# Eight experts' second matmul issued in two halves, and a reordered first phase of the adaptive convolution, in a four-layer network kernel

## What was changed

In `layer01`, `down` computes half of a chunk (two of the four tiles, 8 matmuls) per call and is called at two places, u % 4 == 3 and u % 4 == 1; `fy_ready` counts halves; a half waits until the adds of the half before it are done. The adds of expert e stand at u = 4e + 4 and 4e + 6, before at 4e + 6 and 4e + 7. In phase 1 of `layer2_conv`, DVE's order changes to moments 0, moments 1, normalise 0, and then normalise c + 1, moments c + 2; PE's becomes turn c, squeeze c - 1, sum c; the squeezes of a pair of chunks go to `f0` and `f1` in turn; the waits for the layer's weights move.

```diff
@@ -739,7 +739,7 @@
                     norm_f.normalise(ve, c, k, tile_of(core, c), lambda i: fxn[:, i, :], fxn_ready)
 
                 def add_experts(c, k, e, h):
-                    ve.wait_ge(fy_ready, E * c + e + 1)
+                    ve.wait_ge(fy_ready, 2 * E * c + 2 * e + h + 1)
                     if e == 0:
                         have(ve, "yb", c, 1)
                     else:
@@ -767,11 +767,10 @@
                             flow_in(c + 1, 0)
                         if u == 22 and has(c, 3):
                             router.route(ve, c + 3, 1 - k, logits, logits_ready, [0])
-                        if u == 2 and has(c, 1):
-                            add_experts(c + 1, 1 - k, E - 1, 0)
-                            add_experts(c + 1, 1 - k, E - 1, 1)
-                        if u >= 6 and u % 4 >= 2 and has(c, 2):
-                            add_experts(c + 2, k, u // 4 - 1, u % 4 - 2)
+                        if u in (0, 2) and has(c, 1):
+                            add_experts(c + 1, 1 - k, E - 1, u // 2)
+                        if u >= 4 and u % 2 == 0 and has(c, 2):
+                            add_experts(c + 2, k, u // 4 - 1, u % 4 // 2)
                         if u == 3 and has(c):
                             make_over(c, 1)
                         if u == 3 and has(c, 1):
@@ -1058,10 +1057,10 @@
                     nc.tensor.matmul(h_bank[:], w["l0f_w1"][:, e, f * P:(f + 1) * P], fxc[:, k, :], start=True, stop=True
                                      ).then_inc(h_ready, 1)
 
-                def down(c, e):
+                def down(c, e, h):
                     pe.wait_ge(hidden_ready, TILES * c + FT * e + FT)
-                    wait_reuse(pe, added, CT * (E * c + e))
-                    for i in range(CT):
+                    wait_reuse(pe, added, CT * (E * c + e) + 2 * h)
+                    for i in (2 * h, 2 * h + 1):
                         for f in range(FT):
                             mm = nc.tensor.matmul(fy_bank[:, i * P:(i + 1) * P], hidden[:, (FT * e + f) % 4, i * P:(i + 1) * P],
                                                   w["l0f_w2"][:, e, f, :], start=(f == 0), stop=(f == FT - 1))
@@ -1079,7 +1078,7 @@
                         if u == 0 and has(c):
                             project_dt(c, k, 1)
                         if u == 1 and has(c, 1):
-                            down(c + 1, E - 1)
+                            down(c + 1, E - 1, 1)
                         if u in (2, 8, 19) and has(c):
                             project_bc(c, k, {2: 1, 8: 2, 19: 3}[u], 0)
                         if u in (3, 9) and has(c):
@@ -1116,8 +1115,10 @@
                             up(c + 2, k, u // 2 + 1)
                         if u == 30 and has(c, 3):
                             up(c + 3, 1 - k, 0)
+                        if u % 4 == 3 and has(c, 2):
+                            down(c + 2, u // 4, 0)
                         if u % 4 == 1 and u > 1 and has(c, 2):
-                            down(c + 2, u // 4 - 1)
+                            down(c + 2, u // 4 - 1, 1)
 
                 loop_of_steps(pe, step)
 
@@ -1362,6 +1363,7 @@
             def _(pool):
                 core.clear_last_layer()
                 nc.gpsimd.memset(f[:], 0.0).then_inc(edge_zero, 1)
+                core.wait_weights(pool, "l2c")
 
                 def step(c, k, more):
                     if more:
@@ -1376,8 +1378,6 @@
 
             @block.vector
             def _(ve):
-                core.wait_weights(ve, "l2c")
-
                 def moments(c, k):
                     norm.moments_of(ve, c, k, tile_of(core, c))
 
@@ -1387,15 +1387,17 @@
 
                 def first():
                     moments(0, 0)
+                    moments(1, 1)
                     normalise(0, 0)
 
-                def step(c, k, more):
-                    if more:
-                        moments(c + 1, 1 - k)
+                def step(c, k):
+                    if has(c, 1):
                         normalise(c + 1, 1 - k)
-
-                steps(ve, first, step)
-
+                    if has(c, 2):
+                        moments(c + 2, k)
+
+                steps_ahead(ve, first, step)
+                core.wait_weights(ve, "l2c")
 
                 own = [0]
 
@@ -1479,14 +1481,16 @@
                     nc.scalar.activation(xc[:, k, :], turn[:], ACT.Copy).then_inc(xc_ready, 1)
 
                 def pair(it):
-                    for k in range(2):
-                        columns(2 * it + k, k)
                     act.wait_ge(f_ready, it + 1)
                     nc.scalar.activation(f[:, it, EDGE:EDGE + SIDE, EDGE:EDGE + SIDE],
-                                         f0[:, 0:HW].rearrange("p (h w) -> p h w", h=SIDE), ACT.Relu,
+                                         f_bank[it % 2][:, 0:HW].rearrange("p (h w) -> p h w", h=SIDE), ACT.Relu,
                                          bias=w["l2c_conv_b"][:, 0:1]).then_inc(f_done, 1)
 
-                pairs_of_chunks(act, pair)
+                for c in range(NC):
+                    columns(c, c % 2)
+                    if c % 2 == 0 and c > 0:
+                        pair(c // 2 - 1)
+                pair(PAIRS - 1)
                 act.wait_ge(sums_ready, NC)
                 nc.scalar.activation(image_sum[:], small[:, 128:128 + B], ACT.Copy).then_inc(summed, 1)
                 act.wait_ge(g_ready, 1)
@@ -1522,24 +1526,29 @@
                         mm = nc.tensor.transpose(turn[:, i * P:(i + 1) * P], xn[:, k, i, :], w["const_ident"][:])
                     mm.then_inc(turned, 1)
 
-                def pair(it):
-                    for k in range(2):
-                        c = 2 * it + k
-                        turn_x(c, k)
-                        for t in range(CT):
-                            mm = nc.tensor.matmul(small[:, bass.ds(128 + c * CB + t // 2, 1)], xn[:, k, t, :], core.ones[:, 0:1],
-                                                  start=(t % 2 == 0), stop=(t % 2 == 1))
-                        mm.then_inc(sums_ready, 1)
-                        pe.wait_ge(xc_ready, c + 1)
-                        if k == 0:
-                            wait_reuse(pe, f_done, it)
-                        for b in range(CB):
-                            j = CB * k + b
-                            mm = nc.tensor.matmul(f0[O * j:O * j + O, 0:HW], w["l2c_conv_w"][:], xc[:, k, b * HW:(b + 1) * HW],
-                                                  start=True, stop=True)
-                    mm.then_inc(f_ready, 1)
-
-                pairs_of_chunks(pe, pair)
+                def add_up(c, k):
+                    for t in range(CT):
+                        mm = nc.tensor.matmul(small[:, bass.ds(128 + c * CB + t // 2, 1)], xn[:, k, t, :], core.ones[:, 0:1],
+                                              start=(t % 2 == 0), stop=(t % 2 == 1))
+                    mm.then_inc(sums_ready, 1)
+
+                def squeeze(c, k):
+                    pe.wait_ge(xc_ready, c + 1)
+                    if k == 0:
+                        wait_reuse(pe, f_done, c // 2 - 1)
+                    for b in range(CB):
+                        j = CB * k + b
+                        mm = nc.tensor.matmul(f_bank[c // 2 % 2][O * j:O * j + O, 0:HW], w["l2c_conv_w"][:],
+                                              xc[:, k, b * HW:(b + 1) * HW], start=True, stop=True)
+                    if k == 1:
+                        mm.then_inc(f_ready, 1)
+
+                for c in range(NC):
+                    turn_x(c, c % 2)
+                    if c > 0:
+                        squeeze(c - 1, (c - 1) % 2)
+                    add_up(c, c % 2)
+                squeeze(NC - 1, 1)
                 pe.wait_ge(summed, 1)
                 for j in range(JS):
                     mm = nc.tensor.matmul(small[O * j:O * j + O, 0:GROUPS], w["l2c_conv_w"][:], image_sum[:, j::JS],
```

## The program it belongs to

```python
def _L0_ffn_ref(x, w1, b1, w2, b2, wg, bg):        # 8 experts, D=128, F=256
    logits = xf @ wg + bg
    top_vals, top_idx = jax.lax.top_k(logits, 2)
    ...                                            # combine: (tokens, experts)
    h = relu(einsum('td,edf->etf', xf, w1) + b1[:, None, :])
    y = einsum('etf,efd->etd', h, w2) + b2[:, None, :]
    out = einsum('etd,te->td', y, combine)

def _L2_conv_ref(x, conv_w, conv_b, ...):          # x: layer norm over channels
    f = relu(einsum('nchw,oc->nohw', x, cw) + conv_b)      # 128 -> 32 channels
    g = relu(einsum('nc,oc->no', x.mean((2, 3)), cw) + conv_b)
    ...                                            # 5x5 and 3x3 kernels made from g
    y1 = depthwise 5x5 of f;  y2 = depthwise 3x3, dilation 2, of f
    out = einsum('nchw,oc->nohw', concatenate([y1, y2]), fuse_w) + fuse_b

x = x + L0_conv(ln(x)); t = t + _L0_ffn_ref(ln(t)); x = x + L1_conv(ln(x)) ...
```

## Where the time went without the edit

| | before |
|---|---|
| median of 3 runs | 1305.71 us (1299.51 to 1306.64) |
| the profiled execution's own time | 1305.01 us |
| its span | 1303.2 us |
| granted PE clock, mean over the span | 0.849 |
| busy: PE / DVE / ACT / POOL | 1008.4 / 1006.2 / 586.6 / 521.9 us |
| DVE busy in 400:500 us | 93.56 us of 100 |
| PE busy in 400:500 us | 81.77 us of 100 |

### Profiler output for the unedited kernel

How to read it: one execution, slowest core, us unless ns; L and a number is a source line. 1 busy time by engine, 2 the same in 40 slices (tenths; PEclk the granted TensorE clock), 3 DMA queues, 4 the chain that set the end, 5 groups by cost and what they waited for, 6 DMA issues and landing times. The chain is left out here.

```text
span 1303.2 us, 15265 instructions
## 1 busy us (share of the span) xinstructions
PE 1008.4 (77%) x4346; PEld 590.7 (45%) x4346; DVE 1006.2 (77%) x2454; ACT 586.6 (45%) x962; POOL 521.9 (40%) x433
## 2 busy tenths in 40 slices
PE   5588878878778788787686475538778689999996
PEld 4354534434444433443343211116656346666665
DVE  6433398898999989989988878855477878877863
ACT  0123456446546546465474354313315245555552
POOL 2001165564565655656646666531150123222200
PEclk9699888789888989989998665557958879999998
DMA  6000388777976987878879889932000000000000
GB/s 191 5 1 1 92 198 195 194 180 176 219 185 172 217 194 186 207 174 212 210 185 230 196 211 237 241 86 89 1 1 1 1 1 1 9 9 9 17 10 16
DMA packets 50767, 154.93 MB, mean 119 GB/s; under 512 B 10370, under 2 KB 12260, under 8 KB 50428
## 3 DMA queue, kind: packets, MB, share of 16 engines
q1 hardware_dynamic: 45904, 149.84, 47.7%
q10 hardware_dynamic: 4780, 4.13, 1.0%
HBM read 143.46 MB, written 10.49 MB: 118 GB/s over the span
## 5 line engine op out<-in xcount | busy, mean ns | idle before, releaser
L599 POOL TENSOR_TENSOR l1c_read<-l1c_state,l1c_c 128x512 f32<-128x512 f32 x256 | 329.8, 1290 | 300.6 <-DVE l1c_state L731 282.2
L731 DVE TENSOR_TENSOR_SCAN l1c_state<-l_dec_bank,l1c_inflow 128x512 f32<-128x512 f32 x256 | 311.2, 1216 | 18.6 <-ACT l_dec_bank L872 18.4
L872 ACT ACTIVATE l_dec_bank<-l1c_lanes,l1c_a_neg 128x510 f32<-128x510 f32 x256 | 175.8, 687 | 216.1 <-DMA l1c_lanes<-scratch 108.4
L1058 PE MATMUL l_h_bank<-l0f_xc,w_l0f_w 128*128 128x512 f32 x256 | 162.9, 722 | 51.1 <-ACT l0f_hidden L890 50.6
L724 DVE TENSOR_TENSOR l1c_inflow<-l1c_lanes,l_b_bank 128x512 f32<-128x512 f32 x256 | 173.0, 676 | 22.4 <-DMA l1c_lanes<-scratch 19.8
L1066 PEld LDWEIGHTS l_fy_bank<-w_l0f_w,l0f_hidden 128*128 128x128 f32 x1024 | 138.0, 212 | 37.2 <-issue 36.0
L1066 PE MATMUL l_fy_bank<-w_l0f_w,l0f_hidden 128*128 128x128 f32 x1024 | 141.6, 297 | 4.2 <-DVE xt L749 4.2
L749 DVE SCALAR_TENSOR_TENSOR xt<-l_fy_bank,l0f_combine,xt 128x128 f32<-128x128 f32 x256 | 75.8, 338 | 65.8 <-PE l_fy_bank L1066 64.1
L890 ACT ACTIVATE l0f_hidden<-l_h_bank,w_l0f_b 128x512 f32<-128x512 f32 x128 | 86.6, 677 | 63.2 <-PE l_h_bank L1058 63.2
L1792 DVE SCALAR_TENSOR_TENSOR xt<-l_y_bank,l3c_combine,xt 128x128 f32<-128x128 f32 x256 | 72.1, 345 | 48.0 <-PE l_y_bank L1968 47.3
L995 PE MATMUL l_y_bank<-l1c_read,l1c_fold 128*32 128x512 f32 x512 | 84.3, 736 | 27.1 <-POOL l1c_read L599 27.1
(11 more groups left out here) (257 smaller groups left out, 1679.4 us busy)
## 6 DMA issues: line engine op xcount, KB each, us to landing
l1c_lanes<-scratch SPq DMA_DIRECT2D x256, 512.0 KB, 6.6
scratch<-l1c_delta SPq DMA_DIRECT2D x16, 512.0 KB, 3.1
xt<-in_x SPq DMA_DIRECT2D x8, 256.0 KB, 5.9
w_l0f_w<-in_l0f_w ACTq DMA_DIRECT2D x2, 1024.0 KB
out<-xt SPq DMA_DIRECT2D x8, 256.0 KB, 2.1
w_l3c_w<-in_l3c_w SPq DMA_DIRECT2D x3, 512.0 KB, 5.4
w_l1f_fc<-in_l1f_fc ACTq DMA_DIRECT2D x2, 256.0 KB, 3.0
w_l2c_fuse<-in_l2c_fuse SPq DMA_DIRECT2D x2, 256.0 KB, 2.9
```

The costliest lines, as they stand in the source:

```text
L599: nc.gpsimd.tensor_tensor(read[:, u % READS, :], state[:, u % STATES, :], c_all[:, group(u) % 2, :], ALU.mult).then_inc(read_done, 1)
L731: nc.vector.tensor_tensor_scan(state[:, u % STATES, :], dec_bank[u % 2][:], inflow[:, u % DEEP, :], 0.0, ALU.mult, ALU.add).then_inc(state ...
L872: nc.scalar.activation(images(dec_bank[u % 2][:]), images(lanes[:, u % RING, 0, :]), ACT.Exp, scale=a_neg[:, j:j + 1]).then_inc(decay_read ...
L1058: nc.tensor.matmul(h_bank[:], w["l0f_w1"][:, e, f * P:(f + 1) * P], fxc[:, k, :], start=True, stop=True).then_inc(h_ready, 1)
```

## Forecast, written ahead of the run

DVE was taken to set the pace in layer01's steady loop and PE in the fill. The terms summed as 1305.7 - 8 - 6 - 0.5 = about 1291 us; with clock and handshake costs 1294 us was likeliest, range 1281 to 1307 us.

## Timing with the edit

The kernel now needs 1.5% less time.

| | before | after |
|---|---|---|
| median | 1306.18 us (1299.51 to 1307.96, 4 runs) | 1286.74 us (1283.40 to 1289.79, 4 runs) |
| ratio to the kernel before | | 0.9846, 95% interval 0.9816 to 0.9877 |
| span of the profiled execution | 1303.2 us | 1281.6 us (its own time 1283.4 us) |
| granted PE clock, mean over the span | 0.849 | 0.858 |
| start of the first scan | 161.6 us | 148.3 us |

The account below looks back on a forecast made before the run.

Parts of the forecast that it names:

- a margin of 3 us: Whole kernel: PE's denser work may lower its granted clock and added handshakes may cost, so 1294 us likeliest, not 1291.
- the term of the fill: Fill, where PE sets the pace: half downs stand in PE's relu wait, about 0.4 us less for each of 16 experts, 6 us.
- the term of the loop: Steady loop of layer01: half downs take away a third to a half of DVE's 21.8 us bank waits, about 8 us.
- The rival that I had named: layer01: PE loses its lead, DVE waits 1 us more at each of 64 experts' turns, near 1315 us; chance of slower 0.14.
- Phase 1 of layer 2's convolution: Layer 2's convolution: DVE's order in effect unchanged, idle 1.21 us per chunk stays; gain 0 to 1 us.

## Review

### Why the time fell, and where the prediction was off

The main cause is the fill of the pipeline, ahead of the first scan. There PE is the limit, and half a down now stands in the 0.78 us for which PE waited for ACT's relu: an expert takes 3.84 us and not 4.55, and the first scan starts at 148.3 us and not 161.6. With the half downs for the first two chunks alone, and all else as before, the kernel took 1289.64 us against 1305.47 (ratio 0.9866, 0.9824 to 0.9908), which is nearly all of the whole change's gain (ratio 0.9846, and 0.9868 when timed again). With halves for the other six chunks alone it took 1306.42 us against 1304.62 (ratio 1.0031, 1.0004 to 1.0059). The first scan starts 12.8 to 14.3 us earlier in all four traces that have the halves in the fill, 6.8 us earlier where whole downs stand at the earlier places, and 1.1 us later in the two traces whose fill is as before. Where the fill has the halves the medians fell by 16 to 19 us; the 2 to 6 us beyond the earlier first scan are about the width of the intervals and are given to nothing.

**The prediction's direction and time.** It forecast 1294 us, 1281 to 1307, faster. Measured: 1286.74 us. Its sum, 1291 us before a margin of 3 us for a lower clock and for handshakes, came near by luck: the term of the fill was about half of what the fill gave, and the term of the loop stood for a gain that the runs do not show.

**The fill: predicted 6 us, measured about 13.** The mechanism was right: in the fill PE sets the pace, and a half down now stands behind each up, while ACT computes the relu that the next up needs. The size failed in three ways.

First, I took 5.0 us for an expert from a stretch in which PE also turned the routing weights; undisturbed, one takes 4.55 us before (two ups, the down, and 0.78 us of waiting), and 3.84 us after, with no waiting left. That is 0.7 us an expert, not 0.4, which was a guess that each up would find its relu only nearly done.

Second, the fill's order counts beside its density. With the down matmul left whole but moved to the earlier place, an expert still took 4.55 us, and yet the first scan came 6.8 us earlier. That part I had not priced. A mark halfway separates the parts: layer 1's first matmul for chunk 0 starts at 115.90 us before, at 112.13 us with whole downs at the earlier places, and at 106.74 us after the change. Of these 9.2 us, 3.8 come without the split, and eight experts of chunk 0 at 0.71 us each would give 5.7 more (an estimate). The 3.8 us are not order alone: the first of the two falls of the clock told below lies in this stretch of the kernel before, and not in that of the whole downs. The earlier places are worth nothing that can be told without the split: they ended at 1303.28 us, ratio 0.9983 (0.9956 to 1.0009), as the loop then took 704.0 us, and DVE waited for the bank 32.6 us where it waited 12.1.

Third, the clock. Before, PE was granted 0.90 of its full clock between 100 and 150 us of the span, after 0.97:

```profile
100.00:150.00 50.00, 39.54 (x156) 23.55 (x156) 16.57 (x62) 22.30 (x32) 8.35 (x7) 0.90 0.06 20
```

```profile
100.00:150.00 50.00, 42.66 (x190) 25.27 (x190) 21.22 (x71) 24.73 (x37) 8.71 (x8) 0.97 0.25 58
```

The columns are the stretch, its length, busy time and count of PE, PEld (PE's weight loads), DVE, ACT and POOL, the granted clock, the DMA share and GB/s. Before, the clock fell twice. At 101.87 us a pair of ups takes 1.88 us and the down behind it 2.86, where they take 1.13 and 1.95 at the full clock: 1.7 us. At 139.73 us, after PE had stood still for 2.53 us, it fell again, for a pair of ups, the routing scores and a down that take 1.12, 0.95 and 1.95 us at the full clock: 3.4 us.

```profile
139.73 2.08 PE L1058 MATMUL l_h_bank<-l0f_xc,w_l0f_w 128*128 128x512 f32 x2 [2.53 <-ACT l0f_hidden L890]
141.59 1.72 PE L1036 MATMUL l_work_bank<-w_l0f_wg,l0f_xc 128*128 128x8 f32 x8
143.16 3.58 PE L1066 MATMUL l_fy_bank<-w_l0f_w,l0f_hidden 128*128 128x128 f32 x16
```

After, it fell once, for a pair of ups, the turn of a chunk and a half down that take 1.12, 0.63 and 1.13 us at the full clock: 1.5 us.

```profile
125.29 2.07 PE L1057 MATMUL l_h_bank<-l0f_xc,w_l0f_w 128*128 128x512 f32 x2 [0.88 <-ACT l0f_hidden L889]
127.16 1.06 PE L1028 MATMUL l_work_bank<-w_const_ident,l0f_xn 128*128 128x128 f32 x4
128.01 1.26 PE L1065 MATMUL l_fy_bank<-w_l0f_w,l0f_hidden 128*128 128x128 f32 x8
```

So up to 3.6 of the 13.3 us are clock, an estimate from these two traces. It is not the main part: with the halves in layer01 alone the clock fell between 131 and 139 us (0.93 over the stretch) and the first scan still came at 148.8 us; with the halves in the fill alone it was full all through (1.00) and the first scan came at 147.3. I had feared that denser work would lower the clock; the traces show the contrary in the fill. The Trainium skill, page "TensorE: Matmul & The Clock Gate", section "Part 1: The HAM clock gate", says that the half rate is the default and that activity releases it. The traces agree in the main: the three fills with the old order have the least PE work in this stretch (39.5 us busy) and the lowest clock (0.90), the other five 41.2 to 44.4 us and 0.93 to 1.00. But whole downs at the earlier places, which keep the 0.78 us gaps, were granted 0.97 too, so that closing those gaps is not shown to be what raised it.

**The loop: predicted 8 us, none shown.** This is the step that failed. The reasoning was that DVE waited 21.8 us for PE's down in the loop, and that shorter downs take away a third to a half. The 21.8 us were read from 130 us on, and the first scan starts at 161.6; 11.8 of them lie ahead of 165 us, in the fill. Between 165 and 840 us there were only 12.1 us to gain, six waits of at most 2.0 us. And the halves took none of them away. In the same 675 us DVE waited 15.1 us in the first trace of the change, 17.9 in the second, and 22.7, up to 4.2 at a time, with the halves in layer01 alone:

```profile
DVE xt L749 <- PE l_fy_bank L1065: 15.1, 19, 1.3
```

The halves doubled the places at which there can be a wait. PE in its turn waited 41.6 us for DVE's adds between 130 and 650 us, where it had waited 1.6; its waits for ACT's relu fell from 34.9 to 12.8 us in that stretch, and of that too no gain is shown, since DVE is the limit there. The 9.4 us by which the loop of the first profile is shorter (691.1 against 700.5 us) do not hold: the loop took 698.8 us with the halves in layer01 alone, 701.1 with the halves in the loop alone, and 695.0 us in the whole change's second profile. Executions of one and the same kernel differ by as much: 19 of the kernel before took 1302.36 to 1312.84 us in all. A gain of a few us with halves in both places, where the comparison with the fill alone leaves 2 to 4 us, stays open.

The rival that I had named, PE losing its lead, is real in its wait, but it costs a few us at most (the 0.3% of halves in the loop alone). Its price in the prediction does not follow from its own terms either: 64 experts' turns at 1 us are 64 us, which less 6 us for the fill end near 1364 us and not 1315.

That the halves must take turns on the bank, and cannot overlap PE's second half with DVE's reading of the first, is a condition of the design. The Trainium skill, page "PSUM — Partial Sum Buffer", section "PSUM bank collisions raise a hardware error", states that two engines on one bank and quadrant at once are an error and not a delay, even at different addresses; no run here shows it, and a version with the overlap was not tried.

**Phase 1 of layer 2's convolution: predicted 0 to 1 us, measured 1.0 us in the phase and nothing in the whole.** The step was right for the phase. From the first moments to the sum of the images phase 1 takes 980.78 - 939.79 = 41.0 us before and 957.72 - 917.76 = 40.0 us after; the 1.21 us of idle DVE in every chunk stay, because the moments of chunk c + 2 are followed at once by the normalise of c + 2, with POOL's reciprocal deviation between them, whatever the program calls "ahead". What the prediction did not have is that the 1 us is given back: the tap matmuls that follow (of the 5x5 and 3x3 kernels) start from 985.5 to 1021.5 us before, over 36.0 us, and from 962.4 to 999.3 us after, over 36.9 us. This is no accident of one execution: they take 36.8 to 37.1 us in the three traces with the new order and 35.9 to 36.0 in the five without it, and from the last scan to the end the three take 442.1 to 443.1 us, the five 440.5 to 441.1. In the 10 us behind phase 1 PE's granted clock is 0.57 before and 0.50, that is 1.2 GHz throughout, after:

```profile
981.00:991.00 10.00, 6.38 (x26) 5.25 (x27) 8.52 (x30) 4.18 (x12) 0.00 (x0) 0.57 0.01 2
```

```profile
958.00:968.00 10.00, 6.39 (x23) 5.16 (x24) 8.57 (x30) 3.62 (x11) 0.00 (x0) 0.50 0.00 0
```

Whether the clock is the whole reason is not shown. The new order of phase 1 alone gave 1305.58 us, ratio 0.9984 (0.996 to 1.0009).

### What to carry to other kernels

Look at the fill of a pipelined kernel as a stage of its own: there another engine may set the pace (here PE, with DVE busy 16.57 of 50 us), and a small gap that repeats in it counts, while in the steady loop PE's waits for the same relu fell from 34.9 to 12.8 us and no gain is shown. Cut the stretch from which you price a step at the border of the stage: 11.8 of the 21.8 us that I gave to the loop lay ahead of 165 us. A long piece on an in-order engine is worth cutting when the cut piece can stand in a wait of that engine; with one buffer between two engines the cut made their waits more in number and took none away. And when two profiled executions differ in a stretch, put each part of the change back alone, and profile the same kernel again, before calling it a gain: of the 9.4 us of this loop, 5.5 were left in a second profile and 1.7 in a third execution of the same code.

### What the runs showed of the hardware that I had not expected

The time of an unchanged kernel varies by about half a per cent, and goes along with the granted clock: four executions of the changed kernel took 1283.4, 1286.67, 1286.8 and 1289.79 us at mean granted clocks of 0.858, 0.855, 0.853 and 0.848. The tie is loose: when timed again, one took 1287.5 us at 0.861 and another 1284.47 us at 0.852. And denser work in the fill did not cost clock: the three fills with the old order were granted 0.90 between 100 and 150 us, the five others 0.93 to 1.00, though PE did more work in those 50 us (42.66 us busy against 39.54 in the first pair of traces).
